# A graph network on one core: 8 of 25 gathered columns per chunk of the second convolution pass replaced by table look-ups on TensorE

## The chip, the cores and the metric

The kernel runs on 1 core of one Trainium2 chip. The metric is device time in microseconds (us) of one launch. The engines are TensorE (PE; its weight loads are listed as PEld), VectorE (DVE), ScalarE (ACT), GpSimd (POOL) and SyncE (SP). They run their own instruction streams and meet only at semaphores.

## What is computed

Four graph layers over 12500 nodes with 16 features and 400000 edges, sorted by destination. The part that the change touches is the first layer, two graph convolutions over the same edges:

```python
def gcn_conv(x, row, col, W, b, num_nodes):
    row = jnp.concatenate([row, loop]); col = jnp.concatenate([col, loop])
    h = x @ W
    deg = segment_sum(ones_like(col), col, num_segments=num_nodes)
    dinv = where(deg > 0, rsqrt(deg), 0.0)
    norm = dinv[row] * dinv[col]
    msg = norm[:, None] * h[row]
    return segment_sum(msg, col, num_segments=num_nodes) + b
h = relu(gcn_conv(x, row, col, W1, b1, N))      # first convolution pass
out = gcn_conv(h, row, col, W2, b2, N)          # second convolution pass
```

Two attention layers, a sheaf layer and two relational layers follow. Each of them also reads `table[src]` for every edge and sums over the destination.

## The kernel before

**Seven passes over the edges.** The passes are `GCN1, GCN2, GAT1, GAT2, SHEAF, REL1, REL2`. Each partition holds 3125 consecutive edges, so one "column" is 128 edges, one per partition. A pass walks 125 chunks of `C = 25` columns, in a loop of 25 turns of `NB = 5` buffers. Between the passes stand short node stages: matrix products over all nodes (`linear`), sums (`summed`), and the writing of the next table to DRAM.

**One chunk.** GpSimd issues one indirect DMA per column (L500): 128 rows of the DRAM table, picked by `idx_chunk`, land in `work`. So a chunk costs 25 gathers and a pass 3125. VectorE waits for a chunk's 25 gathers, then runs a segmented running sum over the 25 columns: one scan (L1101) per feature, 16 in the second pass, and 24 in the first. It then hands GpSimd the indices of the chunk that will use this buffer five chunks later (L1092), and SyncE stores the running sums to DRAM (L442). After the last chunk GpSimd gathers each node's last running sum (L559).

**What sets the order.** Every engine's order is the program's. GpSimd may be up to five chunks ahead, because five buffers exist. `s_idx` lets it go, `s_got_early` counts what has landed, `s_run` and `s_kept` guard the store.

**The first pass has more in it.** VectorE also makes one-hots of source ids, which TensorE multiplies and adds up to count how often each node is a source (`count_step` and `count`, L686). A node number is split into `lo` (low 7 bits) and `hi` (the rest, 0 to 97), kept as bf16 in `lo_all` and `hi_all`.

**Where a node's row stands in SBUF.** Before a pass the table is in `node_rows`: partition = `lo`, and 98 blocks of 16 floats in `hi` order, 1568 floats wide. In the second pass TensorE has nothing to do.

Of the kernel before, what the change touches and what calls it, by code (L numbers as in the profile page):

```python
# [30 lines left out]
F32 = mybir.dt.float32  # L31
BF16 = mybir.dt.bfloat16
I32 = mybir.dt.int32
ALU = mybir.AluOpType
# [24 lines left out]
ACC_LOADS = [4, 4, 4, 2]  # L59
PAIR_OF = [0, 1, 0, 1, 2]  # L60
ACC_TILES = [25, 25, 24, 24]
SLOPE = 0.2
# [21 lines left out]

def build_kernel(nc, A, out):
    ctx = ExitStack()
    with ctx:
        def sb(name, shape, dt=F32):
            return ctx.enter_context(nc.sbuf_tensor(name, shape, dt))  # L90

        def sem(name):
            return ctx.enter_context(nc.semaphore(name))

        def dram(name, shape, dt=F32):
            return nc.dram_tensor(name, shape, dt, kind="Internal").ap()
# [7 lines left out]
        running = [dram(f"running{k}", (EDGES, w)) for k, w in enumerate(RUN_W)]  # L104
        spread_rows = {k: dram(f"spread{k}", (EDGES + P, n)) for k, n in SPREAD.items()}
        acc_tables = [dram(f"acc{c}", (ROWS + P, 16)) for c in range(ADDED)]

# [27 lines left out]
        iota_row = sb("iota_row", [P, P])  # L135
        iota_bf = sb("iota_bf", [P, P], BF16)
        iota_p = sb("iota_p", [P, 1])
        spare_edge = sb("spare_edge", [P, 1])
# [80 lines left out]
        hist_hi = [h[:, HC * P:HC * (P + NT)].rearrange("p (c n) -> p c n", n=NT) for h in hist_onehots]  # L219
        type_onehot = piece(C * REL).rearrange("p (c r) -> p c r", r=REL)  # L220

        soff[0] = 0
# [28 lines left out]

        ps = [ctx.enter_context(nc.psum_tensor(f"ps{i}", [P, 1024], F32)) for i in range(4)]
        ps_T, ps_Y, ps_hist, ps_misc = ps
        acc_parts = [ps_T[:, 0:400], ps_T[:, 512:912], ps_misc[:, 0:384], ps_misc[:, 512:896]]
# [52 lines left out]
        s_msg = sem("s_msg")  # L307
        s_vec = sem("s_vec")
        s_q_ready = sem("s_q_ready")
        s_q_used = sem("s_q_used")  # L310
# [58 lines left out]
        def _(sp):  # L369
# [60 lines left out]
            for b in range(NB):  # L430
                sp.sem_inc(s_kept[b], 16)

            def table(n, dst, src):
# [3 lines left out]
            def keep_running(k):  # L437
                kept = running[k].rearrange("(p j) w -> p j w", p=P)
                with sp.Fori(0, NIT) as i:
                    for b in range(NB):  # L440
                        sp.wait_ge(s_run[b], i + (NIT * k + 1))
                        sp.dma_start(kept[:, bass.ds((i * NB + b) * C, C), :],  # L442
                                     run_view(b, RUN_W[k])).then_inc(s_kept[b], 16)
# [41 lines left out]
        def _(pool):  # L485
# [82 lines left out]
        def _(act):  # L568
# [17 lines left out]
            def load_spread(k, b, i):  # L586
# [4 lines left out]
                              ).then_inc(s_spread_in[b], 16)  # L591

            def spread_landed(k):
                act.wait_ge(s_spread_out, N_ENDS * SCATTERED[k])
# [44 lines left out]
            linear(16)  # L639
            linear(32)  # L640
            node_function(small[:, 1, :], small[:, 0, :], ACT.Sqrt)
            linear(16)
# [30 lines left out]
        def _(pe):  # L673
# [5 lines left out]
            def count(kh, turns, before):  # L679
                pe.wait_ge(s_hist_zero, kh + 1)  # L680
                nc.tensor.matmul(ps_hist[:, 0:NT], zero_bf[:, 0:P], zero_bf[:, 0:NT], start=True, stop=False, skip_group_check=True)
                with pe.Fori(0, turns) as i:
                    for b in range(NB):
# [13 lines left out]
            def linear(fi, fo, w):  # L697
# [25 lines left out]
                product(0, NG - 2)  # L723
                product(1, NG - 1)

            def extras(w):
# [109 lines left out]
            for b in range(NB):  # L836
                pe.sem_inc(s_hist_used[b], 1)
            pe.sem_inc(s_lin_taken, 2)
            count(0, SAMPLES // C, 0)
            single(ps_misc[:, 0:NT], upto[:, :], small[:, 0, :])  # L840
# [6 lines left out]
            linear(16, 32, w_gcn1[:, :])  # L847
            linear(32, 16, w_gcn2[:, :])
            extras(RUN_W[GCN2])
            linear(16, 6, w_att1[:, :])  # L850
# [20 lines left out]
        def _(v):  # L871
# [240 lines left out]
            def spread_values(k, b, i, into=None):  # L1112
# [11 lines left out]
                return sv  # L1124

            def edge_chunk(k, i, b):
# [4 lines left out]
                V.tensor_copy(same_c[:, :], same[:, at_c])  # L1131
                then(ts(start_c[:, :], same[:, at_c], -1.0, 1.0, ALU.mult, ALU.add))
# [14 lines left out]
                if k < LATER:  # L1147
                    v.wait_ge(s_got_early[b], (i + (NIT * k + 1)) * (16 * C))
                else:
                    v.wait_ge(s_got_later[b], (i + (NIT * (k - LATER) + 1)) * (16 * C))  # L1150
                v.wait_ge(s_kept[b], (i + (NIT * k + 1)) * 16)
# [3 lines left out]
                elif k == GCN2:  # L1155
                    last = scans(k, b, 16, same_c[:, :], rows)
                elif k in (REL1, REL2):
# [195 lines left out]
            def edge_pass(k, meanwhile=None):  # L1353
# [5 lines left out]
                if meanwhile:  # L1359
                    meanwhile()  # L1360
                if k == REL1:
                    then(V.tensor_copy(lanes_c[:, 0:REL], iota_row[:, 0:REL]))
# [29 lines left out]
            V.tensor_copy(lanes_c, iota_row[:, :])  # L1392
            ts(ident[:, :], iota_row[:, :], iota_p[:, 0:1], None, ALU.is_equal)
            ts(upto[:, :], iota_row[:, :], iota_p[:, 0:1], None, ALU.is_ge)
            ts(below[:, :], iota_row[:, :], iota_p[:, 0:1], None, ALU.is_lt)
# [89 lines left out]
            v.sem_inc(s_rows_ready, 1)  # L1485
            edge_pass(GCN2)
            total = summed(GCN2)
# [110 lines left out]
```

## Time and profile before

| | |
|---|---|
| time, median of 3 runs | 34456.51 us (34424.16 to 34474.83) |
| profiled execution | 34466.59 us, span 34464.7 us |
| busy: GpSimd | 26049.0 us (76%) |
| busy: VectorE | 13237.0 us (38%) |
| busy: TensorE matmul / weight load | 8695.8 us (25%) / 6511.6 us (19%) |
| mean granted TensorE clock | 0.637 |

### The profile page before, as it was taken

What the parts mean: (1) busy time and instruction counts of PE and PEld (TensorE: products, weight loads), DVE (VectorE), ACT (ScalarE), POOL (GpSimd) and SP (SyncE); (2) the same over time, 40 slices, a digit from 0 to 9 for tenths busy, and PEclk for the clock granted to TensorE, in tenths of its full rate; (3) what the DMA queues carried; (4) which work ended last, traced back from release to release, by engine and by line L of the source; (5) the groups of instructions that cost most, each with busy time, mean ns of one, the idle gap of its engine ahead of it and who ended that gap; (6) DMA issues with size and microseconds to landing.
All of it is one profiled execution on the core that took longest, in us unless ns stands there. A gap on an engine that the chain in (4) does not pass through costs nothing.

```text
span 34464.7 us, 172454 instructions
## 1 busy us (share of the span) xinstructions
PE 8695.8 (25%) x38093; PEld 6511.6 (19%) x38093; DVE 13237.0 (38%) x43255; ACT 956.3 (3%) x1694; POOL 26049.0 (76%) x24811
## 2 busy tenths in 40 slices
PE   0000100000000010000078888888883000010000
PEld 0000100000000010000056666666662000010000
DVE  3333311101444432222267777777774333311111
ACT  0000000000000000000000000000000000000000
POOL 7777777776777757777688888888886777767777
PEclk9999955555555555555577777878775555555555
DMA  1111111110111111111111111111111111111111
GB/s 36 39 35 27 16 13 13 13 13 11 31 33 32 33 24 25 29 28 29 22 12 11 12 12 11 12 11 12 12 11 45 29 30 29 29 20 13 13 13 13
DMA packets 1253899, 735.39 MB, mean 21 GB/s; under 512 B 709702, under 2 KB 1178998, under 8 KB 1248886
## 3 DMA queue, kind: packets, MB, share of 16 engines
q0 software_dynamic: 989760, 273.11, 11.0%
q1 hardware_dynamic: 185286, 350.16, 2.8%
q10 hardware_dynamic: 78192, 104.20, 1.0%
q8 instruction: 305, 5.00, 0.1%
q14 instruction: 356, 2.92, 0.0%
HBM read 319.29 MB, written 406.50 MB: 21 GB/s over the span
## 4 chain that ended last, share of the span: by engine, by line
POOL 74%; issue 22%; PE 2%; DVE 1%; DMA 0%; POOLq 0%; ACT 0%; DVEq 0%; SPq 0%
POOL work L500 63%; POOL acc L516 9%; POOL ends L559 2%; PE ps L713 1%; POOL spread L527 1%; PE ps L706 1%; POOL node_rows L494 0%; DVE ends L888 0%; DVE scratch L888 0%; DVE work L888 0%; PE ps L801 0%; DVE work L1101 0%; PE ps L788 0%; PE ps L757 0%; DMA ends<-running,end_idx 0%
## 5 line engine op out<-in xcount | busy, mean ns | idle before, releaser
L500 POOL DMA_INDIRECT work<-table,idx_chunk x15625 | 15905.8, 1018 | 4793.5 <-issue 4759.4
L500 POOL DMA_INDIRECT work<-rel_table,idx_chunk x6250 | 5901.5, 944 | 1985.5 <-issue 1903.6
L801 PE MATMUL ps<-ends,node_rows 128*128 128x400 f32 (+1 forms) x11000 | 3934.8, 510 | 196.8 <-DVE ends L1274 196.8
L1101 DVE TENSOR_TENSOR_SCAN work<-ps,work 128x25 f32<-128x25 f32 x10000 | 1664.3, 248 | 5871.5 <-DMA work<-table,idx_chunk 3079.4
L516 POOL DMA_INDIRECT acc<-add_rows,add_idx x1750 | 3096.1, 1769 | 560.1 <-issue 532.9
L731 PE MATMUL ps<-stage,onehot_p 128*128 128x112 f32 (+4 forms) x196 | 100.2, 615 | 11785.3 <-DVE stage L888 11785.3
L1274 DVE SCALAR_TENSOR_TENSOR ends<-iota_row,scratch 128x1568 f32<-128x1568 f32 x1375 | 2523.8, 1851 | 696.0 <-PE ps L801 676.5
L888 DVE TENSOR_TENSOR work<-work,ps 128x200 f32<-128x200 f32 (+3 forms) x625 | 291.8, 467 | 5805.0 <-DMA work<-rel_table,idx_chunk 5782.3
L801 PEld LDWEIGHTS ps<-ends,node_rows 128*128 128x128 f32 x11000 | 2100.0, 198 | 1720.8 <-DVE ends L1274 350.5
L731 PEld LDWEIGHTS ps<-stage,onehot_p 128*128 128x128 f32 x196 | 48.8, 310 | 11834.4 <-DVE stage L888 11834.4
L695 PE MATMUL ps<-ident,wide 128*128 128x128 f32 x10 | 4.0, 501 | 8107.2 <-DVEq L916 8107.2
L888 DVE TENSOR_TENSOR scratch<-work 128x75 f32<-128x75 f32 (+1 forms) x750 | 132.3, 204 | 4700.3 <-DMA work<-table,idx_chunk 4691.8
L1101 DVE TENSOR_TENSOR_SCAN work<-scratch,work,ps 128x25 f32<-128x25 f32 x10500 | 1679.0, 243 | 8.9
L695 PEld LDWEIGHTS ps<-ident,wide 128*128 128x128 f32 x10 | 2.5, 311 | 8108.3 <-DVEq L916 8108.3
L757 PE MATMUL ps<-node_rows,w_refl 128*128 128x128 f32 (+1 forms) x6250 | 1328.8, 377 | 97.9 <-ACT scratch L621 97.7
L686 PE MATMUL ps<-scratch 128*128 128x98 bf16 x3250 | 383.2, 279 | 3532.2 <-DVE scratch L888 3532.2
L757 PEld LDWEIGHTS ps<-node_rows,w_refl 128*128 128x128 f32 (+1 forms) x6250 | 1199.9, 279 | 276.0 <-ACT scratch L621 128.7
L767 PEld LDWEIGHTS ps<-w_refl,scratch 128*128 128x128 f32 x6250 | 1091.6, 258 | 48.0
L767 PE MATMUL ps<-w_refl,scratch 128*128 128x32 f32 x6250 | 1070.3, 322 | 0.0
L888 DVE TENSOR_TENSOR scratch<-scratch 128x14 f32<-128x14 f32 x1255 | 967.5, 787 | 49.2 <-DVE scratch L888 1.2
L686 PEld LDWEIGHTS ps<-scratch 128*128 128x128 bf16 x3250 | 244.5, 131 | 3670.9 <-DVE scratch L888 3670.9
L888 DVE TENSOR_TENSOR scratch<-weight_lohi,ps 128x640 bf16<-128x640 f32 (+1 forms) x1300 | 860.0, 734 | 26.7 <-DVE scratch L888 26.2
(245 smaller groups left out, 11897.3 us busy)
## 6 DMA issues: line engine op xcount, KB each, us to landing
work<-table,idx_chunk POOLq DMA_INDIRECT x15625, 2.4
work<-rel_table,idx_chunk POOLq DMA_INDIRECT x6250, 2.4
running<-work SPq DMA_DIRECT2D x125, 675.0 KB, 3.1
running<-work SPq DMA_DIRECT2D x375, 200.0 KB, 1.9
running<-work SPq DMA_DIRECT2D x125, 425.0 KB, 2.7
running<-work SPq DMA_DIRECT2D x125, 400.0 KB, 2.4
spread<-ends ACTq DMA_DIRECT2D x29, 1563.0 KB
running<-work SPq DMA_DIRECT2D x125, 300.0 KB, 2.2
```

Source lines behind the costliest of these rows:

```text
L500: pool.indirect_dma_start(rows[:, c, :], None, gathered[k], bass.IndirectOffsetOnAxis(ap=idx_chunk[b][:, c:c + 1], axis=0)).then_inc((s_go ...
L516: pool.indirect_dma_start(acc_tables[c], bass.IndirectOffsetOnAxis(ap=add_idx[b][:, c:c + 1], axis=0), add_rows[b][:, c, :], None, compute ...
L527: pool.indirect_dma_start(spread_rows[k], bass.IndirectOffsetOnAxis(ap=start_idx[:, t:t + 1], axis=0), src[:, t, at_lane:at_lane + n], Non ...
L559: pool.indirect_dma_start(nodes(ends, w)[:, t, :], None, running[k], bass.IndirectOffsetOnAxis(ap=end_idx[:, t:t + 1], axis=0)).then_inc(s ...
L686: last = nc.tensor.matmul(ps_hist[:, 0:NT], hist_lo[b][:, c, :], hist_hi[b][:, c, :], start=False, stop=False, skip_group_check=True)
L706: last = nc.tensor.transpose(ps_lin_T[u][0:fi, t * P:(t + 1) * P], stages[u][:, t, 0:fi], ident[:, :])
L757: last = nc.tensor.matmul(ps_hidden[:, u * P:(u + 1) * P], w_refl1[0:kk, u, :], pair_T[0:kk, g * P:(g + 1) * P], start=True, stop=True)
L767: last = nc.tensor.matmul(ps_Y[:, 32 * col:32 * col + 32], hidden[g % 2][:, u * P:(u + 1) * P], w_refl2[:, :], start=True, stop=True)
L801: last = nc.tensor.matmul(part, lo_hot[:, q * P:(q + 1) * P], src_product[q % 2][:, at:at + n], start=False, stop=False, skip_group_check= ...
L888: return V.tensor_tensor(o, a, b, op)
L1101: last = V.tensor_tensor_scan(cur[:, :, start + f], carry_on, values[:, :, f], prev[:, C - 1, start + f:start + f + 1], ALU.mult, ALU.add)
L1274: V.scalar_tensor_tensor(src_product[q % 2].rearrange("p (t f) -> p t f", f=16), bc_last(iota_row[:, 0:NT], 16), hi_c[:, q:q + 1], bc_mid( ...
```

## The change

1. In the second convolution pass GpSimd gathers only the first 17 columns of each chunk (`FETCHED = 17`). The last 8 (`LOOKED`) are looked up on TensorE: from three bf16 parts of the table in SBUF, whose sum is the fp32 value, multiplied by the one-hot of `lo`. A product with `hi` one-hots and the matrix `elsewhere` adds 2^100 to every block but the wanted one. VectorE takes the minimum over the 98 blocks (`take_found`).
2. The one-hots (`sel`) are made in the first pass. TensorE spreads 8 columns of `lo` and 8 of `hi` over the partitions (16 small matmuls), VectorE compares them with the partition number in 4 instructions (`make_selectors`), and SyncE stores 512 KB per chunk to DRAM. In the second pass ScalarE's queue loads them back, up to five chunks ahead.
3. VectorE splits the table into its parts once at the start of the second pass (`split_table`).
4. PSUM is declared as two tensors of 2048 floats instead of four of 1024. The looked-up columns alternate between the halves, so `same` of the chunk is copied to SBUF (`same_sb`) in this pass.

```diff
+LOOKED = 8
+FETCHED = C - LOOKED
+SEL = 2 * LOOKED * P
 # SyncE, keep_running
+                        if k == GCN1:
+                            sp.wait_ge(s_sel_made, i * NB + (b + 1))
+                            sp.dma_start(sel_dram...[bass.ds(i * NB + b, 1), :, :]..., sel_made[PAIR_OF[b]]).then_inc(s_sel_stored[b], 16)
 # GpSimd
-                fetch_columns(k, b, range(C))
+                fetch_columns(k, b, range(fetched_of(k)))
 # ScalarE, before the second pass
+            def load_selectors():
+                for b in range(NB):
+                    act.wait_ge(s_sel_stored[b], 16 * (NIT + 1))
+                with act.Fori(0, NIT) as i:
+                    for b in range(NB):
+                        act.wait_ge(s_found, (i * NB + b) * LOOKED + LOOKED)
+                        act.dma_start(sel_in[b], sel_dram...).then_inc(s_sel_in[b], 16)
 # TensorE, first pass, ahead of a chunk's counting
+                        for w in range(4):
+                            pe.wait_ge(s_sel_read, i * 4 + (w + 1))
+                            of = lo_all if w < 2 else hi_all
+                            for q in range(4):
+                                col = of[:, bass.ds(i * C + (FETCHED + w % 2 * 4 + q), 1)]
+                                last = nc.tensor.matmul(ps_wide[w][:, q * P:(q + 1) * P], col.to_broadcast([P, P]), ident_bf[:, :], start=True, stop=True)
+                            last.then_inc(s_sel_wide, 1)
 # TensorE, second pass
+            def look_up():
+                pe.wait_ge(s_parts, 1)
+                with pe.Fori(0, NIT) as i:
+                    for b in range(NB):
+                        pe.wait_ge(s_sel_in[b], i * 16 + 16)
+                        for q in range(LOOKED):
+                            found = ps_found[q % 2]
+                            lo_T = sel_in[b][:, q * P:(q + 1) * P]
+                            hi_T = sel_in[b][0:NT, (LOOKED + q) * P:(LOOKED + q + 1) * P]
+                            pe.wait_ge(s_found_taken, (i * NB + b) * LOOKED + (q + 1))
+                            for o, n in found_parts:          # 512, 512, 512, 32
+                                nc.tensor.matmul(found[:, o:o + n], hi_T, elsewhere[0:NT, o:o + n], start=True, stop=False)
+                            for part in table_parts:          # 3 parts
+                                for o, n in found_parts:
+                                    last = nc.tensor.matmul(found[:, o:o + n], lo_T, part[:, o:o + n], start=False, stop=part is table_parts[2])
+                            last.then_inc(s_found, 1)
 # VectorE
+            def make_selectors(i, b):
+                c = i * NB + b
+                made = sel_made[PAIR_OF[b]]
+                ...
+                for w in range(4):
+                    v.wait_ge(s_sel_wide, c * 4 + (w + 1))
+                    then(ts(made[:, w * 512:(w + 1) * 512], ps_wide[w], iota_p[:, 0:1], None, ALU.is_equal))
+                    v.sem_inc(s_sel_read, 1)
+                v.sem_inc(s_sel_made, 1)
+            def take_found(c, rows):
+                for q in range(LOOKED):
+                    v.wait_ge(s_found, c * LOOKED + (NB * LOOKED + q + 1))
+                    then(V.tensor_reduce(rows[:, FETCHED + q, 0:16], ps_found[q % 2].rearrange("p (t f) -> p f t", f=16), AX.X, ALU.min))
+                    v.sem_inc(s_found_taken, 1)
 # edge_chunk
+                if k == GCN2:
+                    then(V.tensor_copy(same_sb[:, :], same[:, at_c]))
+                    take_found(c, rows)
                 if k == GCN1:
+                    make_selectors(i, b)
                     count_step(c, SAMPLES // C)
-            edge_pass(GCN2)
+            edge_pass(GCN2, lambda: split_table(node_rows[:, 0:NT * 16]))
```

**VectorE, one chunk of the second pass, before** (a scan is printed as SCALAR_TENSOR_TENSOR; `work` holds gathered rows and running sums):

```order
L1131 COPY ps<-same 128x25
L893 TENSOR_SCALAR ps<-same 128x25
L1148 ISA
L1151 REGISTER_ALU
L1101 SCALAR_TENSOR_TENSOR work<-ps,work 128x25 x16
L1092 ISA
L1092 COPY idx_chunk<-row_of_src 128x25
```

and in the changed kernel, from the last two of the eight reduces to the first of the next chunk:

```order
L1231 TENSOR_REDUCE work<-ps 128x16
L1230 REGISTER_ALU
L1231 TENSOR_REDUCE work<-ps 128x16
L1261 ISA
L1262 ISA
L1179 SCALAR_TENSOR_TENSOR work<-same_sb,work 128x25 x16
L1170 ISA
L1170 COPY idx_chunk<-row_of_src 128x25
L1240 ISA
L1240 COPY same_sb<-same 128x25
L1230 ISA
L1231 TENSOR_REDUCE work<-ps 128x16
```

Eight reduces over PSUM (128x1568 read, 128x16 written) now stand ahead of the 16 scans and of the hand-over of the indices.

**TensorE, between the node stage and the end of the second pass, before:**

```order
L706 MATMUL ps<-ident,stage 32x128 x7
L713 MATMUL ps<-w_gcn,staged_T 128x16 x14
L729 UNCONDITIONAL_BRANCH
L729 ISA
L731 MATMUL ps<-stage,onehot_p 128x112
```

and in the changed kernel, of which the shown look-up repeats 8 times a chunk (`scratch` holds the table parts, `ends` the loaded one-hots):

```order
L764 MATMUL ps<-ident,stage 32x128 x7
L771 MATMUL ps<-w_gcn,staged_T 128x16 x14
L786 UNCONDITIONAL_BRANCH
L786 ISA
L793 ISA
L795 MATMUL ps<-scratch,ends 128x512 x3
L795 MATMUL ps<-scratch,ends 128x32
L798 MATMUL ps<-scratch,ends 128x512 x3
L798 MATMUL ps<-scratch,ends 128x32
```

TensorE, which only waited in this pass, now has 16 matmuls for each looked-up column.

**VectorE, one chunk of the first pass, before:**

```order
L893 TENSOR_SCALAR ps<-same 128x25
L888 REGISTER_ALU
L888 TENSOR_TENSOR scratch<-etype,ps 128x200
L1107 REGISTER_ALU
L888 REGISTER_ALU
L888 TENSOR_TENSOR scratch<-weight_lohi,ps 128x640
```

and in the changed kernel:

```order
L966 TENSOR_TENSOR scratch<-etype,ps 128x200
L1208 ISA
L1210 ISA
L970 TENSOR_SCALAR scratch<-ps,iota_p 128x512
L1210 REGISTER_ALU
L970 TENSOR_SCALAR scratch<-ps,iota_p 128x512
L1210 REGISTER_ALU
```

The four 128x512 comparisons stand between the one-hot of the edge type and the counting one-hots; before, nothing stood between them.

## Rows read from the trace of the kernel before

**Rows 1.** Page, part 4: the chain that ended last, by engine.
```profile
POOL 74%; issue 22%; PE 2%; DVE 1%; DMA 0%; POOLq 0%; ACT 0%; DVEq 0%; SPq 0%
```

**Rows 2.** Stretches in first, second, third pass: length, busy per engine (count), PEclk, DMA.
```profile
2000.00:3000.00 1000.00, 94.33 (x800) 60.20 (x800) 365.07 (x1216) 0.00 (x0) 756.21 (x801) 1.00 0.15 30
...
6000.00:7000.00 1000.00, 0.00 (x0) 0.00 (x0) 99.30 (x608) 0.00 (x0) 756.01 (x802) 0.50 0.11 13
...
14000.00:15000.00 1000.00, 0.00 (x0) 0.00 (x0) 283.37 (x1568) 6.91 (x32) 756.11 (x801) 0.50 0.18 28
```

**Rows 3.** Groups by form, second pass: busy us, mean ns, idle before.
```profile
L500 POOL DMA_INDIRECT work<-table,idx_chunk x3109 | 2935.4, 944 | 960.3 <-issue 946.8 <-DVE idx_chunk L1092 13.5
L1101 DVE TENSOR_TENSOR_SCAN work<-ps,work 128x25 f32<-128x25 f32 x1984 | 332.3, 247 | 3444.5 <-issue 2755.3 <-DMA work<-table,idx_chunk 689.1
```

**Rows 4.** Groups by form, first pass.
```profile
L500 POOL DMA_INDIRECT work<-table,idx_chunk x3125 | 2950.7, 944 | 972.2 <-issue 951.7 <-DVE idx_chunk L1092 20.5
L888 DVE TENSOR_TENSOR scratch<-weight_lohi,ps 128x640 bf16<-128x640 f32 x625 | 508.0, 813 | 26.2 <-DVE scratch L888 26.2
...
L686 PE MATMUL ps<-scratch 128*128 128x98 bf16 x3125 | 368.4, 279 | 3513.4 <-DVE scratch L888 3513.4
```

**Rows 5.** Timeline, second pass, one chunk's end: start us, length us, what.
```profile
6013.19 2.68 DVE L1101 TENSOR_TENSOR_SCAN work<-ps,work 128x25 f32<-128x25 f32 x16 [27.79 <-issue]
6013.26 0.94 POOL L500 DMA_INDIRECT work<-table,idx_chunk  x1 [0.30 <-issue]
6014.51 0.94 POOL L500 DMA_INDIRECT work<-table,idx_chunk  x1 [0.30 <-issue]
...
6016.11 0.18 DVE L1092 COPY idx_chunk<-row_of_src 128x25 int32 x1 [0.25 <-DVE work L1101]
```

**Rows 6.** Chain in order of time: the second pass's first and last pieces.
```profile
4388.47 0.99 POOL work L500
...
8292.16 2.69 DVE work L1101 x16
...
8297.81 0.96 POOL ends L559
```

**Rows 7.** Groups by form, whole run: a PSUM read and two reduces.
```profile
L888 DVE TENSOR_TENSOR ends<-ps,scratch 128x512 f32<-128x512 f32 x375 | 259.3, 692 | 403.4 <-PE ps L778 403.4
...
L1245 DVE TENSOR_REDUCE scratch<-scratch 128x50 f32<-128x800 f32 x125 | 122.0, 976 | 0.0
...
L1540 DVE TENSOR_REDUCE scratch<-work 128x1568 f32<-128x6272 f32 x3 | 32.3, 10770 | 0.1
```

**Rows 8.** Timeline, TensorE, sheaf pass at clock 1.00.
```profile
20002.32 0.98 PE L767 MATMUL ps<-w_refl,scratch 128*128 128x32 f32 x8
...
20026.67 10.80 PE L801 MATMUL ps<-ends,node_rows 128*128 128x400 f32 x32 [0.70 <-DVE ends L1274]
```

**Rows 9.** Stretches of 1 us, sheaf pass and a later node stage (columns as rows 2).
```profile
20040.00:20041.00 1.00, 0.00 (x0) 0.00 (x0) 0.29 (x1) 0.00 (x0) 0.70 (x2) 0.63 0.00 0
...
20071.00:20072.00 1.00, 1.00 (x4) 0.59 (x4) 0.22 (x1) 0.00 (x0) 0.69 (x2) 1.00 0.05 2
...
26241.00:26242.00 1.00, 1.00 (x5) 0.68 (x4) 0.11 (x1) 0.57 (x1) 0.00 (x0) 0.50 0.00 0
```

**Rows 10.** Timeline, TensorE: the first 400-wide matmuls before 20071, and 26241.
```profile
20068.72 3.60 PE L801 MATMUL ps<-ends,node_rows 128*128 128x400 f32 x7
...
26241.32 2.07 PE L713 MATMUL ps<-w_rel,staged_T 16*128 16x128 f32 x8
```

**Rows 11.** Timeline, sheaf pass: VectorE and the GpSimd DMA beside it, two pairs.
```profile
20016.85 1.85 DVE L1274 SCALAR_TENSOR_TENSOR ends<-iota_row,scratch 128x1568 f32<-128x1568 f32 x1 [1.19 <-PE ps L801]
...
20017.73 1.78 POOL L500 DMA_INDIRECT work<-table,idx_chunk  x1 [0.30 <-issue]
...
20048.51 1.54 POOL L516 DMA_INDIRECT acc<-add_rows,add_idx  x1 [0.30 <-issue]
20048.63 0.99 DVE L1244 TENSOR_REDUCE scratch<-scratch 128x50 f32<-128x800 f32 x1
```

**Rows 12.** Page, part 6: the largest store per chunk, KB, us to landing.
```profile
running<-work SPq DMA_DIRECT2D x125, 675.0 KB, 3.1
```

More of the change, by code:

```diff
@@ L83, with fetched_of, fetched_before @@
 N_LOADS = 28
+def fetched_of(k):
+    return FETCHED if k == GCN2 else C
+def fetched_before(k):
+    first = 0 if k < SHEAF else SHEAF
+    return 16 * NIT * sum(fetched_of(j) for j in range(first, k))
 def build_kernel(nc, A, out):
@@ L220, in build_kernel @@
         type_onehot = piece(C * REL).rearrange("p (c r) -> p c r", r=REL)
+        sel_made = [piece(SEL // 2).bitcast(BF16) for _ in range(3)]
+        soff[0] = 0
+        elsewhere = piece(NT * 8).bitcast(BF16)
+        table_parts = [piece(NT * 8).bitcast(BF16) for _ in range(3)]
+        table_left = piece(NT * 16)
+        sel_in = [ends[:, b * (SEL // 2):(b + 1) * (SEL // 2)].bitcast(BF16) for b in range(NB)]
         soff[0] = 0
@@ L249, in build_kernel @@
         earlier = node_rows[:, DIRECT * P:(DIRECT + 4) * P]
[L252 to L253 removed]
+        ps = [ctx.enter_context(nc.psum_tensor(f"ps{i}", [P, 2048], F32)) for i in range(2)]
+        ps_T, ps_Y, ps_hist, ps_misc = [ps[i // 2][:, (i % 2) * 1024:(i % 2 + 1) * 1024] for i in range(4)]
+        ps_found = [ps[u][:, 0:NT * 16] for u in range(2)]
+        found_parts = [(o, min(512, NT * 16 - o)) for o in range(0, NT * 16, 512)]
+        ps_wide = [ps_T[:, 0:512], ps_Y[:, 0:512], ps_misc[:, 0:512], ps_misc[:, 512:1024]]
         acc_parts = [ps_T[:, 0:400], ps_T[:, 512:912], ps_misc[:, 0:384], ps_misc[:, 512:896]]
@@ L308, in build_kernel @@
         s_vec = sem("s_vec")
+        s_sel_wide = sem("s_sel_wide")
+        s_sel_read = sem("s_sel_read")
+        s_sel_made = sem("s_sel_made")
+        s_sel_stored = [sem(f"s_sel_stored{b}") for b in range(NB)]
+        s_sel_in = [sem(f"s_sel_in{b}") for b in range(NB)]
+        s_parts = sem("s_parts")
+        s_found = sem("s_found")
+        s_found_taken = sem("s_found_taken")
         s_q_ready = sem("s_q_ready")
@@ L682, in count @@
                 with pe.Fori(0, turns) as i:
+                    if kh == 1:
+                        for w in range(4):
[3 more added lines that the diff above has]
+                                col = of[:, bass.ds(i * C + (FETCHED + w % 2 * 4 + q), 1)]
+                                last = nc.tensor.matmul(ps_wide[w][:, q * P:(q + 1) * P], col.to_broadcast([P, P]), ident_bf[:, :],
+                                                        start=True, stop=True)
+                            last.then_inc(s_sel_wide, 1)
                     for b in range(NB):
@@ L724, in linear @@
                 product(1, NG - 1)
+            def look_up():
[12 more added lines that the diff above has]
+                                for o, n in found_parts:
+                                    last = nc.tensor.matmul(found[:, o:o + n], lo_T, part[:, o:o + n], start=False,
+                                                            stop=part is table_parts[2])
+                            last.then_inc(s_found, 1)
             def extras(w):
@@ L1124, in spread_values, with split_table @@
                 return sv
+            def make_selectors(i, b):
+                c = i * NB + b
+                made = sel_made[PAIR_OF[b]]
+                before, turn = [(2, -1), (3, -1), (0, 0), (1, 0), (4, -1)][b]
+                v.wait_ge(s_sel_stored[before], i * 16 + 16 * (turn + 2))
+                for w in range(4):
[3 more added lines that the diff above has]
+                v.sem_inc(s_sel_made, 1)
+            def split_table(rows):
+                left = table_left
+                then(ts(elsewhere[0:NT, :].rearrange("p (t f) -> p t f", f=16), bc_last(iota_row[0:NT, 0:NT], 16), iota_p[0:NT, 0:1], -NOT_HERE,
+                        ALU.is_equal, ALU.mult))
+                then(ts(elsewhere[0:NT, :], elsewhere[0:NT, :], NOT_HERE, None, ALU.add))
+                then(V.tensor_copy(table_parts[0], rows))
+                then(tt(left, rows, table_parts[0], ALU.subtract))
+                then(V.tensor_copy(table_parts[1], left))
+                then(tt(left, left, table_parts[1], ALU.subtract))
+                then(V.tensor_copy(table_parts[2], left))
+                v.sem_inc(s_parts, 1)
+                v.sem_inc(s_found_taken, 2)
+            def take_found(c, rows):
[3 more added lines that the diff above has]
+                    v.sem_inc(s_found_taken, 1)
             def edge_chunk(k, i, b):
@@ L1130, in edge_chunk @@
                 rows, run, prev = rows_view(b, f_in), run_view(b, w), run_view((b - 1) % NB, w)
-                V.tensor_copy(same_c[:, :], same[:, at_c])
-                then(ts(start_c[:, :], same[:, at_c], -1.0, 1.0, ALU.mult, ALU.add))
+                if k == GCN2:
+                    then(V.tensor_copy(same_sb[:, :], same[:, at_c]))
+                    take_found(c, rows)
+                else:
+                    V.tensor_copy(same_c[:, :], same[:, at_c])
+                    then(ts(start_c[:, :], same[:, at_c], -1.0, 1.0, ALU.mult, ALU.add))
                 if k == GCN1:
                     then(tt(type_onehot, bc_last(etype[:, at_c], REL), bc_mid(lanes_c[:, 0:REL], C), ALU.is_equal))
+                    make_selectors(i, b)
                     count_step(c, SAMPLES // C)
@@ L1155, in edge_chunk @@
                 elif k == GCN2:
-                    last = scans(k, b, 16, same_c[:, :], rows)
+                    last = scans(k, b, 16, same_sb[:, :], rows)
                 elif k in (REL1, REL2):
```

21 lines of the change are left out of this document (17 added, 4 removed).

## The prediction

> **What bounds the kernel now.** I read the chain that ended last first: 74% GpSimd and 22% "issue" between its DMAs [rows 1]. So the kernel is one long queue of indirect DMAs. Then the stretches: in the second pass 1000 us hold 99 us of VectorE, nothing of TensorE and 802 GpSimd instructions, one every 1.25 us [rows 2]. The timeline gives the step exactly: gathers start 1.25 us apart, 0.94 us of work and 0.30 us of issue [rows 5]. By form the sum of 944 ns and the 0.3 us holds for all 3109 recorded gathers of the pass, and for the 3125 of the first [rows 3, 4]. Nobody else is waited for: the scans' idle time ends with the gathers' landing, while GpSimd waits for indices only 13.5 us in the whole pass. From the first gather to the first gather of ends, the second pass takes 8297.8 - 4388.5 = 3909 us [rows 6], or 31.3 us a chunk: 25 x 1.25.
>
> **What is removed.** 8 x 125 = 1000 gathers of 1.25 us. A chunk then costs GpSimd 17 x 1.25 = 21.2 us, about 21.4 with its share of the loop's end (31.3 less 25 x 1.248 now). If nothing else were late, the pass would take 125 x 21.4 = 2680 us. Now it must be asked what is late next, and two engines have new work of just that size.
>
> **TensorE, per looked-up column.** 16 matmuls: 12 of 512 columns and 4 of 32, all bf16. No 512-wide bf16 matmul is in the trace. Two rows price it. 32 fp32 matmuls of 400 or 384 columns take 10.80 us at clock 1.00, 0.338 us each or 0.86 ns a column [rows 8]. Bf16 matmuls of 98 columns in the first pass follow one another at a pace of about 0.08 us, 0.82 ns a column (five in 0.59 us, the last one's own length 0.28 taken off [rows 4]). The clock column reads 1.00 there [rows 2], but 98 columns in 82 ns is just one column per period of 1.2 GHz, and 0.86 ns for fp32 is two periods of 2.4 GHz. I read this as one period a column for bf16, two for fp32, and take the first pass as running at the lower level whatever the column says (no change of the clock is recorded before 4257 us). So at 2.4 GHz: 12 x 512 x 0.42 = 2.58 us. The 32-wide ones are bound by loading weights: fp32 takes 0.12 us (8 in 0.98 [rows 8]), bf16 I take at half of it less the latency in the row, 0.05, so 0.20 for four. Sum 2.78 us a column at 2.4 GHz and about 5.5 at 1.2 GHz. Per chunk 22.2 or 44 us.
>
> **VectorE, per looked-up column.** A reduce over 1568 floats in PSUM. 800 floats take 976 ns, so 143 ns and 1.04 ns an element; a PSUM operand costs no more (692 ns for 512 [rows 7]). That gives 1.78 us, and with the semaphores 1.9. The other end is the reduce of 6272 floats with a wide stride: 10770 ns, 1.72 ns an element [rows 7], so 2.7 us. I take 1.8, since the two near sizes agree, and keep 2.7 as a rival. Per chunk 8 x 1.9 = 15.2 us and 3.5 us for the rest: scans 2.68 to 2.9, the copies of indices and `same` after them [rows 5]. Together 18.7 us, under GpSimd's 21.4.
>
> **How the two interlock.** There are two halves of PSUM. TensorE may start column q when VectorE has taken q-2. Within a chunk TensorE (2.78) is the slower and never waits. But at the chunk's end VectorE takes column 7, does the 3.5 us, and only then takes column 0 of the next, which has long been ready. TensorE meanwhile fills two halves and stops. So the loop of one chunk is: six columns (2 to 7) on TensorE, 6 x 2.78 = 16.7; reduce 7, 1.9; the rest, 3.5; reduce 0, 1.9; two hand-overs and the fill of the array, 0.4 (estimate). Sum 24.4 us. That is more than 21.4 of GpSimd, 22.2 of TensorE and 18.7 of VectorE alone. GpSimd is no longer the bound in this pass, it will wait for `idx_chunk`. TensorE idles some 2.2 us per chunk in that gap.
>
> **The clock.** All rests on TensorE at 1.00. In the second pass it now stands at 0.50 [rows 2]. In the sheaf pass the clock fell to 0.50 at 20040.3, after TensorE had stood still since 20037.5 [rows 8, 9], and it was back at 1.00 at 20071, 2.3 us after the first 400-wide matmuls began [rows 9, 10]. The look-ups are such wide streams, with no rest while the clock is low, since TensorE is then far behind. So the clock rises within the first columns. The gap of 2.2 us is a bit shorter than the 2.8 us after which it fell, so I expect it to fall in some chunks and be back some 2 to 3 us into the next stream, each fall costing some 1.5 to 3 us. In one chunk of four that is 0.6 us a chunk. So 25.0 us a chunk.
>
> **First pass.** Per chunk TensorE gets 16 matmuls of 128 columns (1.7 us at 0.11), VectorE 4 comparisons of 0.69 us [rows 7], SyncE one store of 512 KB. VectorE is busy 365 of 1000 us and idles 19 us of each 31 us chunk, waiting for gathers, so 3 us go beside. TensorE makes the spread columns of the next chunk while VectorE still waits. A store of 675 KB per chunk lands in 3.1 us [rows 12], and the pass with it, the third, has the same 756 us of GpSimd per 1000 and 801 instructions [rows 2]. SyncE's store of the running sums now stands behind the store of the one-hots in the same queue; it has five buffers' time. So zero, with up to 0.2 us a chunk (25 us) kept in the range. Cover: GpSimd's queue; without it this would cost the 3 us x 125 = 375 us.
>
> **Start and load.** `split_table` is 7 instructions of 1568 elements, at most 1.8 us each: 12 us ahead of the first chunk, beside the first gathers. TensorE starts only then and cold: 25 us in all before the loop is in step. ScalarE's loads of 512 KB run five chunks ahead and nothing else is in that queue; free, by the same row of 675 KB.
>
> **Sum.** Second pass 125 x 25.0 + 25 = 3150 us in place of 3909: 759 us less. 34466.6 - 759 = 33708, and the profiled execution lies 10 us above the median: **33700 us**.
>
> **A rule on who holds up GpSimd.** In the sheaf pass a gather started at 20017.73, 0.9 us before the end of a 1568-wide VectorE instruction with two SBUF inputs, and took 1.78 us in place of 0.94. A GpSimd DMA beside a reduce took 1.54, so the reduce beside it did not stretch it by much [rows 11]. The Trainium skill (SBUF — State Buffer, Who interferes with whom) says that VectorE with two SBUF inputs shares a port with GpSimd and locks it, and that `tensor_reduce` never does. By that rule, and the trace agrees in both pairs, the new reduces leave the gathers alone. If they held them up all the same, see the third rival.
>
> **Rivals.** (1) *The clock stays at 0.50, slower than before.* Place: the look-up stream of the second pass. Price: 5.5 us a column, 44 us a chunk, 5500 us for the pass, 34456 + 25 + 5500 - 3909 = **36070** . It decides from a pace of 3.9 us a column on (31.3 / 8). For it: TensorE at full occupation with 16-row matmuls stayed at 0.50 [rows 9, 10], so not every work raises the clock. Against it: the look-ups use 98 to 128 rows and are wide as the ones that raised it. 10%. (2) *The reduce is slow with its stride*: 2.7 us. Then VectorE bounds: 8 x 2.8 + 3.5 = 25.9 us, TensorE's gaps grow to over 3 us in each chunk, the clock falls in each, some 2.5 us more: 28.4 us, pass 3575, **34120**. For it: the one strided reduce in the trace; against: its inner stride is 6272 bytes, here 64. The Trainium skill (PSUM — Partial Sum Buffer, Specifications) says that PSUM lines are 8 bytes and that access that is not contiguous slows matmuls much; each read here takes another line. No run here shows that for VectorE yet. 16%. (3) *Gathers are held up by reduces*, or TensorE's weight loads are not hidden behind bf16: a gather half of the time at 1.78 us and half at 0.94 [rows 11] makes 17 x (1.36 + 0.30) = 28.2 us; 16 weight loads of 0.05 laid bare give 3.5 us a column, 28 us. Pass 3500 to 3525 and the start's 25, **34090**. 10%. (4) *Better than thought*: no fall, smaller latencies, TensorE's 22.2 us bound: 2800, **33350**. 8%. (5) *Nothing gained*: the sum of (2) and (3), over 30.7 us a chunk. 3%.
>
> **How the numbers follow.** The forecast has 52%, rival 1 10%, rival 2 16%, rival 3 10%, rival 4 8%, rival 5 3%, and 1% for a slower case that I do not see. 0.2% (69 us) is about what a measurement of this kernel tells from no change. Faster: 52 + 16 + 10 + 8 = 86%; same 3%; slower 11%. The range reaches from rival 4 to rivals 2 and 3 with their spread, 33350 to 34200, and leaves out rivals 1 and 5.
>
> **What would show it.** Right: in the second pass some 25 us between the hand-overs of indices, GpSimd waiting for `idx_chunk` some 3.5 us a chunk, TensorE over 85% busy at a clock near 0.9, reduces of 1.8 us, the other passes unchanged to a few us. Wrong: a clock of 0.50 with TensorE busy throughout; reduces of over 2 us; gathers over 0.95 us in this pass; a first pass longer than 3930 us; TensorE's pace of a 512-wide matmul other than 0.215 us.

## The result, and the profile after

| | before | after |
|---|---|---|
| median | 34465.67 us | 33631.64 us (33610.83 to 33636.7, 4 runs) |
| ratio to before | | 0.9759, 95% interval 0.9742 to 0.9776 |
| profiled execution | 34466.59 us | 33631.95 us, span 33630.1 us |
| second pass, first gather to first gather of ends | 3909 us | 7473.8 - 4393.4 = 3080 us |
| busy: GpSimd / VectorE / TensorE | 76 / 38 / 25% | 75 / 46 / 35% |

The change is 2.4% faster. 33700 us were forecast. The second pass alone is 829 us shorter, against 835 in the profiled executions as a whole; nothing else moved by more than some ten microseconds.

The stretches of 1000 us after the change (first pass, then second pass; columns as in [rows 2]):

```profile
2000.00:3000.00 1000.00, 175.64 (x1322) 114.89 (x1322) 461.24 (x1344) 0.00 (x0) 755.85 (x801) 1.00 0.19 47
```

```profile
5000.00:6000.00 1000.00, 907.62 (x5207) 416.84 (x5205) 712.23 (x1064) 0.00 (x0) 652.96 (x693) 0.97 0.16 36
```

The first row has the same GpSimd as [rows 2] before, 756 us and 801 instructions, with VectorE at 461 in place of 365 and TensorE at 176 in place of 94: the first pass swallows its new work. In the second pass GpSimd falls from 756 to 653 us. It now waits for somebody, and TensorE is busy 91%.

By form, second pass after the change (busy us, mean ns, idle before):

```profile
L539 POOL DMA_INDIRECT work<-table,idx_chunk x2125 | 2008.7, 945 | 988.7 <-issue 616.2 <-DVE idx_chunk L1170 372.5
L1231 DVE TENSOR_REDUCE work<-ps 128x16 f32<-128x1568 f32 x997 | 1785.7, 1791 | 804.9 <-PE ps L798 760.5 <-DVE work L1231 27.3
```

Against [rows 3]: a gather still takes 945 ns, and GpSimd's wait for `idx_chunk` went from 13.5 to 372.5 us. The reduce takes 1791 ns. VectorE in turn waits 760 us for TensorE.

The chain that ended last, from 4390 to 7480 us, no longer runs over GpSimd. It goes over TensorE's look-ups (L798, L795) and VectorE's reduces and scans (L1231, L1179) in turn:

```profile
by line: PE ps L798 50.8%; PE ps L795 17.8%; DVE work L1231 14.5%; DVE work L1179 11.6%; issue 2.5%; DVE same_sb L1240 0.8%; DVE idx_chunk L1170 0.4%; DVEq L1170 0.3%; DVEq L1230 0.2%; DVEq L1232 0.2%; POOL ends L598 0.2%; DMA table<-node_r
```

### The profile page after: what moved, and what is told of

Its sections match the earlier page's. It is cut to its first block, busy times and chain, and to the rows that moved or that the text cites. A ratio compares the mean times of both kernels' runs of the same rounds, so it can differ in the third digit from the quotient of the medians.

```text
span 33630.1 us, 216725 instructions
## 1 busy us (share of the span) xinstructions
PE 11797.6 (35%) x56093; PEld 8009.2 (24%) x56093; DVE 15412.3 (46%) x44638; ACT 955.5 (3%) x1694; POOL 25083.2 (75%) x23811
## 4 chain that ended last, share of the span: by engine, by line
POOL 67%; issue 20%; PE 8%; DVE 3%; DMA 0%; DVEq 0%; POOLq 0%; ACT 0%; SPq 0%
POOL work L539 55%; POOL acc L555 9%; PE ps L798 5%; POOL ends L598 2%; PE ps L795 2%; DVE work L1231 1%; PE ps L771 1%; DVE work L1179 1%; POOL spread L566 1%; PE ps L764 1%; POOL node_rows L533 0%; DVE ends L966 0%; DVE scratch L966 0%; DVE work L966 0%; PE ps L877 0%
## 5 line engine op out<-in xcount | busy, mean ns | idle before, releaser
L539 POOL DMA_INDIRECT work<-table,idx_chunk x14625 | 14948.3, 1022 | 4818.1 <-issue 4425.4
L798 PE MATMUL ps<-scratch,ends 128*128 128x512 bf16 x12000 | 2218.3, 332 | 0.0
L1179 DVE TENSOR_TENSOR_SCAN work<-ps,work 128x25 f32<-128x25 f32 x8000 | 1329.4, 249 | 1817.0 <-DMA work<-table,idx_chunk 1808.1
L1231 DVE TENSOR_REDUCE work<-ps 128x16 f32<-128x1568 f32 x1000 | 1791.1, 1791 | 807.6 <-PE ps L798 763.2
L1179 DVE TENSOR_TENSOR_SCAN work<-scratch,work,ps 128x25 f32<-128x25 f32 x10500 | 1679.1, 243 | 8.9
L798 PEld LDWEIGHTS ps<-scratch,ends 128*128 128x128 bf16 x12000 | 959.6, 97 | 1109.0 <-issue 69.2
```

The source lines that it names most:

```text
L539: pool.indirect_dma_start(rows[:, c, :], None, gathered[k], bass.IndirectOffsetOnAxis(ap=idx_chunk[b][:, c:c + 1], axis=0)).then_inc((s_go ...
L798: last = nc.tensor.matmul(found[:, o:o + n], lo_T, part[:, o:o + n], start=False, stop=part is table_parts[2])
L1179: last = V.tensor_tensor_scan(cur[:, :, start + f], carry_on, values[:, :, f], prev[:, C - 1, start + f:start + f + 1], ALU.mult, ALU.add)
L1231: then(V.tensor_reduce(rows[:, FETCHED + q, 0:16], ps_found[q % 2].rearrange("p (t f) -> p f t", f=16), AX.X, ALU.min))
```

## How one chunk goes

The timeline of TensorE and VectorE at a chunk's end (start us, length us, what; weight loads left out):

```profile
6014.71 1.79 DVE L1231 TENSOR_REDUCE work<-ps 128x16 f32<-128x1568 f32 x1 [0.90 <-PE ps L798]
...
6017.40 1.79 DVE L1231 TENSOR_REDUCE work<-ps 128x16 f32<-128x1568 f32 x1 [0.90 <-PE ps L798]
...
6019.54 2.83 DVE L1179 TENSOR_TENSOR_SCAN work<-same_sb,work 128x25 f32<-128x25 f32 x16 [0.35 <-DVE work L1231]
...
6020.57 2.17 PE L798 MATMUL ps<-scratch,ends 128*128 128x512 bf16 x12
...
6022.62 0.18 DVE L1170 COPY idx_chunk<-row_of_src 128x25 int32 x1 [0.25 <-DVE work L1179]
...
6023.07 1.79 DVE L1231 TENSOR_REDUCE work<-ps 128x16 f32<-128x1568 f32 x1
...
6024.98 1.49 PE L795 MATMUL ps<-scratch,ends 98*128 98x512 bf16 x4 [2.24 <-DVEq L1232]
```

Two reduces start 2.69 us apart: that is TensorE's time for a column, and VectorE idles 0.90 us in each. After the last one come 0.35 us, 2.83 us of scans, the copies, and the first reduce of the next chunk, which ends at 6024.86. Only then does TensorE go on, having stood 2.24 us. The indices of the next chunk come 23.8 us after these in the usual case (82 of 124 chunks, 23.85 us in the mean). The other 42 hold a fall of the clock and take 25.82 us in the mean. All together: 24.5 us.

The difference of these two means is not the price of a fall, for another term is in it. The chunk in which the loop turns, one in five, is longer by itself: 24.62 us in the three cases without a fall, against 23.82 in the 79 other chunks without one. Like compared with like, a fall of 3.4 us costs 1.56 us in an ordinary chunk (21 of them, 25.38 us) and 1.50 at the turn's end (19, 26.12 us); the two falls of 6.8 us cost 2.8 us each. Spread over all chunks, the falls are 0.54 us and the turn's end 0.15 us.

One such fall: TensorE's start after its rest, and the clock in stretches of 1 us:

```profile
5999.39 0.84 PE L795 MATMUL ps<-scratch,ends 98*128 98x512 bf16 x4 [2.64 <-DVEq L1232]
```

```profile
6000.00:6001.00 1.00, 1.00 (x7) 0.44 (x6) 1.00 (x1) 0.00 (x0) 0.88 (x1) 0.94 0.13 8
6001.00:6002.00 1.00, 1.00 (x5) 0.42 (x4) 0.28 (x1) 0.00 (x0) 0.81 (x1) 0.50 0.14 8
...
6004.00:6005.00 1.00, 1.00 (x6) 0.46 (x5) 1.00 (x1) 0.00 (x0) 0.69 (x2) 0.85 0.09 8
```

TensorE had rested 2.64 us, started again at 5999.4, and the clock fell 1.5 us later, as it already worked. It came back after 3.4 us. Rest and fall go together: of the 124 rests in this pass, the 25 of 2.5 us or more (most of them at the end of the loop's turn of five chunks) have 22 falls, the 32 of 2.2 to 2.4 us have 17, the 67 of 2.10 to 2.15 us have 3. The rest's length is not all. From the third to the ninth turn of the loop, the rest after the turn's first hand-over was 2.2 to 2.4 us and had no fall; from the tenth on it was 2.23 us and had one every time, recorded 0.2 us before TensorE started again. The Trainium skill (TensorE: Matmul & The Clock Gate, HAM oscillation) warns of kernels whose bursts and rests make the clock go up and down; the trace agrees, 42 times in this pass, with rests of 2.1 to 2.8 us where the section's example has waits of 3 to 5 us.

## The experiments

The theory: the pace of the second pass is set by a loop that runs over both engines. Six columns of TensorE, then VectorE's last reduce, scans, copies and first reduce, all in series, because there are only two halves of PSUM; falls of the clock come on top. The chief rival: TensorE's stream, falls included, is the bound by itself, 24.5 / 8 = 3.06 us a column, wherever VectorE's work stands. All runs were timed beside the kernel before, whose median was 34488.68 us beside the first four and 34429.2 us beside the last three; the ratios carry the comparison. "Period" is the mean time between two hand-overs of indices. In the two runs with the scans between the reduces the last one is left out: the last chunk has no reduces between its scans and takes 3.3 and 7.4 us.

### Selectors only

```diff
 def fetched_of(k):
-    return FETCHED if k == GCN2 else C
+    return C
-            load_selectors()
-            look_up()
-                    take_found(c, rows)
-            edge_pass(GCN2, lambda: split_table(node_rows[:, 0:NT * 16]))
+            edge_pass(GCN2)
```

> The first half of the change alone: the one-hots are made and stored in the first pass, nothing is looked up, all 25 columns of the second pass are gathered. Theory (GpSimd's queue of gathers hides all of it): the first pass keeps its 3930 us, the second its 3909, total 34466 within 15 us. Rival (the loss in the first pass is real but hidden by noise, since VectorE and SyncE's queue have 3 us more per chunk): up to 0.2 us a chunk, 34490.

Ratio 1.0002 (0.9992 to 1.0012), 34495.7 us. The first pass:

```profile
2000.00:3000.00 1000.00, 173.92 (x1312) 113.71 (x1312) 461.01 (x1345) 0.00 (x0) 756.34 (x800) 1.00 0.19 47
```

VectorE, TensorE and SyncE's queue carry the whole new work, and GpSimd goes its pace. Making the one-hots is free. The 7 us between the medians are within the interval, so the rival's 25 us can't be excluded by the time alone. The traces exclude it. From the first gather to the last, the first pass is 3907 us here and 3901 before, but in the changed kernel, with the same new work in it, it is 3900. And this run's second pass, which has no new work, is longer by as much: 3916 us against 3909. The 6 us are a difference between executions (a gather takes 2 ns more in this one) and not the selectors' price.

### Scans between the reduces

```diff
+            def gcn2_chunk(i, b, more=True):
+                then(V.tensor_copy(same_sb[:, :], same[:, at_c]))
+                for q in range(LOOKED):
+                    if more:                      # column q of the NEXT chunk
+                        v.wait_ge(s_found, c * LOOKED + (NB * LOOKED + LOOKED + q + 1))
+                        then(V.tensor_reduce(ahead[:, FETCHED + q, 0:16], ps_found[q % 2]..., AX.X, ALU.min))
+                        v.sem_inc(s_found_taken, 1)
+                    if q == 0:
+                        ...                       # waits for this chunk's gathers and store
+                    for f in (2 * q, 2 * q + 1):
+                        last = V.tensor_tensor_scan(cur[:, :, f], same_sb[:, :], rows[:, :, f], prev[:, C - 1, f:f + 1], ALU.mult, ALU.add)
+                then(last)
+                v.sem_inc(s_run[b], 1)
+                hand_indices(GCN2, b, c + NB)
```

The first chunk's eight columns are taken ahead of the loop, and the last turn is written out.

> The changed kernel with VectorE's order alone changed in the second pass: the 16 scans of a chunk stand in pairs between the 8 reduces of the next one. No work is added or left out. Theory (the loop that sets the pace is VectorE's turn at a chunk's end, in which TensorE has filled both halves and stops 2.2 us): VectorE never leaves TensorE waiting, the period is the largest of TensorE 8 x 2.69 = 21.5, GpSimd 21.45, VectorE 8 x 1.9 + 3.5 = 18.7; 21.6 us, no fall of the clock; pass 2730, total 33280 (33240 to 33330). Rival (TensorE's own stream with the clock's falls, 24.5 / 8 = 3.06 us a column, is the bound wherever the scans stand): 24.5 us a chunk, 33630.

33304.24 us, ratio 0.9653 (0.9637 to 0.9669). Period 21.60 us, pass 2718 us, no fall of the clock. A stretch, and two columns of the timeline:

```profile
5000.00:6000.00 1000.00, 991.06 (x5806) 467.40 (x5925) 840.03 (x1203) 0.00 (x0) 756.55 (x799) 1.00 0.19 40
```

```profile
6001.04 1.79 DVE L1243 TENSOR_REDUCE work<-ps 128x16 f32<-128x1568 f32 x1 [0.31 <-PE ps L798]
6001.52 2.17 PE L798 MATMUL ps<-scratch,ends 128*128 128x512 bf16 x12
6002.98 0.44 DVE L1249 TENSOR_TENSOR_SCAN work<-same_sb,work 128x25 f32<-128x25 f32 x2
6003.73 1.79 DVE L1243 TENSOR_REDUCE work<-ps 128x16 f32<-128x1568 f32 x1 [0.31 <-PE ps L798]
```

The scans stand where VectorE idled 0.9 us, TensorE is busy 99% and the clock reads 1.00. From 4500 to 7000 us 94% of the chain that ended last is TensorE's look-ups. No work left the kernel; some of it only changed its place. The rival (33630) is excluded, and with the same arithmetic this kernel is faster than both kernels of the case.

### Six columns

```diff
+USED = 6
+SKIP = LOOKED - USED
-    return FETCHED if k == GCN2 else C
+    return C - USED if k == GCN2 else C
-                        for q in range(LOOKED):
+                        for q in range(SKIP, LOOKED):
```

The counts of the semaphores follow.

> Six columns looked up in place of eight (the one-hots for eight are still made); GpSimd gathers 19. Theory: the loop of TensorE and VectorE needs 4 x 2.69 + 7.7 = 18.5 us, so GpSimd bounds again with 19 x 1.248 + 0.25 = 23.95 us; it never waits for indices; the clock falls in far more chunks, since TensorE rests 6 us in each, without cost; pass 3020, total 33570. Rival (a looked-up column costs GpSimd's queue something too, by the port or by the loads of one-hots): over 24.3 us a chunk, 33630 or more.

33556.58 us, ratio 0.9726 (0.9709 to 0.9742). Period 23.77 us, which is 19 gathers of 1.25. GpSimd is never kept waiting (`issue` is all that its waits show), at 756.38 us per 1000, and the clock falls 123 times, for 6.8 us in most, without harm. So six looked-up columns are at least as good as eight in the changed kernel (ratio 0.9726 against 0.9759): the two more columns save GpSimd 2 x 1.25 us a chunk and lose it to the loop.

### Two parts of the table

```diff
-                            for part in table_parts:
+                            for part in table_parts[0:2]:
-                                                            stop=part is table_parts[2])
+                                                            stop=part is table_parts[1])
```

> The table's third bf16 part is not multiplied, so looked-up rows have 16 bits of precision: 12 matmuls a column in place of 16. Theory: a column takes 2.02 us, the loop 6 x 2.02 + 7.7 = 19.8 us, VectorE alone 18.7, so GpSimd bounds at 21.45 us; the gap at the chunk's end grows and the clock falls in more chunks, 1.5 us each, partly hidden: 21.5 to 22 us, pass 2720 to 2780, total 33300. Rival (VectorE's reduces or the hand-overs bound, not TensorE): 24 us, 33600.

33376.73 us, ratio 0.9679 (0.9663 to 0.9695). Period 22.41 us where 21.5 to 22 were expected, and a pass of 2814 us where 2720 to 2780 were: with rests of 3.4 to 4.1 us the clock falls in 123 chunks, and their periods lie between 21.5 and 23.8 us. The one chunk without a fall took 20.0, as the loop's 19.8 says. The expected size was off by the falls. Away from the turn's end, the 49 chunks with a fall of 3.4 us take 21.64 us, so 1.65 more than the one without, and the 50 with a fall of 6.8 us take 22.76, 2.8 more; both are past GpSimd's 21.2, behind which they were to hide. The rival, 24 us, is excluded.

### One more step in the loop

```diff
                 hand_indices(k, b, c + NB)
+                if k == GCN2:
+                    then(V.tensor_reduce(small[:, 3, 0:16], table_left.rearrange("p (t f) -> p f t", f=16), AX.X, ALU.min))
```

> The changed kernel with one more reduce of 1568 floats in SBUF (1.8 us, its result is not used) on VectorE after each chunk's indices are handed over. Theory: it stands in the loop that sets the pace, so a chunk without a fall of the clock takes 23.85 + 1.85 = 25.7 us; TensorE rests 4 us, the clock falls in nearly every chunk, and a fall costs 2.0 us as it does now: 27.7 us; the pass grows by 400 us, total 34030 (33980 to 34100). Rival (falls cost nothing, chunks are long for other reasons): 25.7 us, 33780. Rival (VectorE has slack in each chunk, 19 of 24.5 us): no change, 33632.

34193.52 us, ratio 0.9931 (0.9914 to 0.9947): 29.0 us a chunk, 160 us over the forecast and outside its range. By form:

```profile
L1231 DVE TENSOR_REDUCE work<-ps 128x16 f32<-128x1568 f32 x939 | 1681.9, 1791 | 946.1 <-PE ps L798 904.2 <-DVE work L1231 25.8
...
L1302 DVE TENSOR_REDUCE small<-scratch 128x16 f32<-128x1568 f32 x117 | 322.6, 2757 | 0.0
```

The added reduce took 2.76 us and not 1.8. It is the same instruction over the same pattern (98 elements, 64 bytes apart, 16 times), once from PSUM and once from SBUF. With it and the wait behind it TensorE's rest grew from 2.11 to 4.97 us, so the loop without a fall is 23.8 + 2.9 = 26.7 us (estimate; all 124 chunks now have a fall). Half of the falls last 3.4 us, and away from the turn's end their chunks take 28.32 us, 1.6 more; the other half last 6.8 us, and their chunks take 29.48, 2.8 more. So VectorE's 7 idle us a chunk were no slack at this place, and a fall costs what it costs in the changed kernel and with two parts: 1.5 to 1.65 us when it is short, 2.8 when it is long. The 2.0 us of the expectation had the turn's end in it.

### Half the reduce

```diff
-NOT_HERE = 2.0 ** 100
+NOT_HERE = 0.0
-...ps_found[q % 2].rearrange("p (t f) -> p f t", f=16), AX.X, ALU.min))
+...ps_found[q % 2][:, 0:784].rearrange("p (t f) -> p f t", f=16), AX.X, ALU.min))
```

> The reduces read 784 of the 1568 floats, and the matrix of 2^100 is all zero, so the looked-up rows are not the table's: VectorE's reduce is 0.96 us in place of 1.79, TensorE's work is the same. Theory: two reduces stand in the loop, 2 x 0.83 less: 22.2 us without a fall, TensorE rests 0.5 us and the clock does not fall: pass 2800, total 33345. Rival (TensorE's stream at 3.06 us a column with its falls is the bound): 24.5 us, 33630. Rival (GpSimd's gathers are held up by reduces): their mean falls under 945 ns.

33322.42 us, ratio 0.9675 (0.9659 to 0.9691). Reduce and gather by form:

```profile
L539 POOL DMA_INDIRECT work<-table,idx_chunk x2120 | 2004.7, 946 | 706.2 <-issue 626.9 <-DVE idx_chunk L1170 79.4
L1231 DVE TENSOR_REDUCE work<-ps 128x16 f32<-128x784 f32 x1000 | 974.1, 974 | 1349.8 <-PE ps L798 1305.4 <-DVE work L1231 27.4
```

Period 22.4 us, no fall. TensorE's work is untouched, VectorE waits longer for it, and still the chunk is 2.1 us shorter: 1.63 from the two reduces in the loop, the rest the falls. TensorE rests 1.2 us at most. The gather keeps its 946 ns with reduces of half the length, so the reduces hold up no gather.

### Scans between the reduces, and two parts

> The scans in pairs between the reduces, and the table's third part left out (16 bits of precision in looked-up rows). Theory: with the scans spread, TensorE (8 x 2.69 = 21.5) and GpSimd (17 x 1.248 and the loop's end, 21.45) are level, so taking a quarter of TensorE's work away brings next to nothing: 21.4 us a chunk, total 33290 (33270 to 33320). TensorE's rests are short ones, 0.6 us a column, and the clock stays at 1.00. Rival (GpSimd has room, its queue waits for TensorE): 19.5 us, 33050.

The edits are those of the second and the fourth experiment. 33196.89 us, ratio 0.9639 (0.9623 to 0.9655), below the 33270 to 33320 that were expected. The pass takes 2664 us in place of 2718 and the period is 21.18 us where 21.4 were expected. A stretch, and the chain that ended last from 4500 to 7000 us:

```profile
5000.00:6000.00 1000.00, 835.11 (x4431) 360.58 (x4524) 828.73 (x1226) 0.00 (x0) 755.88 (x802) 0.98 0.16 41
```

```profile
by line: POOL work L539 74.8%; issue 25.0%; POOLq L545 0.1%; POOLq L580 0.1%
```

The chain is GpSimd's alone, and 17 gathers of 1.249 us are 21.2 us, the whole period. In the second experiment it was TensorE's, with 8 x 2.69 = 21.5 us. So the two were not quite level. GpSimd waited for no indices there either, for it may run ahead, but it stood 54 us at the pass's end until the last chunk was done; here it stands 7 us. These 47 us are most of the difference. The ratios of the two runs (0.9653 and 0.9639) are within each other's intervals, so the gain shows in the traces and not in the times. With 17 gathers a chunk there is nothing further to win, and this version pays for its little with precision.

One part of the expectation failed: the clock did not stay at 1.00 but fell 34 times, for 3.4 us each, although TensorE never rested longer than 2.6 us in the loop. Thirteen of the falls had no rest of over 2.1 us in the 8 us before them. The chain above has nothing of them, since GpSimd sets the pace.

## Why the prediction was right

**The bound before** and **what is removed**: GpSimd's pace of 1.25 us is unchanged, and it now waits 372 us, 3.0 us a chunk; 3.5 had been forecast. Two small readings are off there, and neither is in the sum. 31.3 less 25 x 1.248 is 0.1 and not 0.2, so GpSimd's own bound is 21.3 us and not 21.4 (in the third and the seventh experiment the period is that of the bare gathers, 23.77 for 19 and 21.18 for 17). And [rows 3] put only 689 of the scans' 3444 idle us down to landing gathers, the rest to "issue"; that the scans wait for gathers follows from the program's order.

**TensorE's column**: 2.69 us measured, 2.78 forecast. A 512-wide matmul starts 0.215 us after the one before it at clock 1.00, as taken, and a 32-wide one takes 0.028 us and not 0.05: 12 x 0.215 + 4 x 0.028 = 2.69. The reading of the first pass, one column per period of 1.2 GHz although the clock column said 1.00, was right. The first look-ups show it. No change of the clock is recorded before 4406.9 us, and the column says 1.00 up to there, yet the same twelve matmuls take 4.08 us before it and 2.17 after:

```profile
4402.00:4403.00 1.00, 1.00 (x5) 0.45 (x4) 0.10 (x1) 0.00 (x0) 0.69 (x2) 1.00 0.09 6
```

```profile
4402.90 4.08 PE L798 MATMUL ps<-scratch,ends 128*128 128x512 bf16 x12
...
4407.50 2.17 PE L798 MATMUL ps<-scratch,ends 128*128 128x512 bf16 x12
```

Before it the 512-wide ones start 0.427 us apart, 0.83 ns a column, which is the pace of the 98-wide ones in the first pass.

**VectorE's reduce**: 1.79 us, as taken. One row can't be split into 143 ns and 1.04 ns an element, as the prediction did, but the two lengths in PSUM bear it out: (1791 - 974) / 784 = 1.04 ns an element and 157 ns. The rest of the turn (scans, copies) was 3.9 us with its waits, 3.5 forecast.

**The interlock**: 24.4 forecast without falls, 23.82 measured. The half microsecond is six columns at 0.09 us less. The sum had no term for the end of the turn of five chunks, which is 0.15 us a chunk. Experiments 2, 5 and 6 each moved one part of the loop and moved the period with it, while TensorE's stream was the same in all three.

**The clock**: falls in one chunk of four and 0.6 us a chunk were forecast, which is some 2.4 us a fall; it was one in three, 42 of 124, at 1.6 us in the mean, 0.54 a chunk. The mechanism stands. That the size does too is partly luck, since more falls and cheaper ones make up for each other. The size of the rest was the thin place of the argument, for a few tenths decide: at 2.1 us the clock hardly ever fell, at 2.6 nearly always. With the scans in their new place, where TensorE is busy 99%, it never fell, and with the added reduce and its rests of 5 us it fell in every chunk. The seventh experiment shows that the longest rest is not the whole condition.

**First pass**: zero, as taken (first experiment, and 3900 us in the changed kernel against 3901).

**Sum**: 3150 us forecast for the second pass, 3080 measured; the 70 us are 0.5 us x 125 of the loop and 9 us of its start (16 in place of 25), and they are the difference of forecast and result.

**The rivals.** The clock did not stay low. The gathers were not held up: 945 ns. The trace before had more to say on this than its one pair in [rows 11]: of the gathers of the sheaf pass, the 137 that started during a reduce took 940 to 952 ns. The slow reduce did not come, but the fifth experiment shows how near it stood: 1.72 ns an element, the price read off the strided reduce of [rows 7], is nearly that of this pattern in SBUF (2757 / 1568 = 1.76), while the same pattern in PSUM costs 1791 / 1568 = 1.14. The argument in the prediction, that the wide inner stride made that row slow, does not hold: 64 bytes cost the same. Nor does the stride set the price by itself, for the same line with two elements per output in place of four, 6272 bytes apart as well, took 3453 ns for 3136 elements, 1.10 each. What does set it was not found. So this part of the forecast was right by luck: the looked-up rows lie in PSUM. The rule of the Trainium skill quoted there (PSUM — Partial Sum Buffer, Specifications), that access to PSUM that is not contiguous is slow, is stated for matmuls, and for this read by VectorE the measurement does not show it.

## What to carry to other kernels

When two engines pass work through two buffers, add up the consumer's whole turn between the last and the first item of a batch, not its load per batch: 3.9 us of other work in one place cost 2.3 us a chunk and the clock's falls, while with its 2.8 us of scans in pieces between the items they cost nothing. Before giving more work to a new engine, compute where the old bound takes over again; here six columns were as good as eight until that turn was broken up. A strided VectorE reduce has a different price in PSUM and in SBUF, so take its price from a row with the operand in the same memory.

## What the runs showed that was not expected

- The same strided reduce (128x16 from 128x1568, 64 bytes between the elements that are reduced) takes 1791 ns from PSUM and 2757 ns from SBUF.
- In the changed kernel a fall of TensorE's clock comes after rests of 2.6 us and hardly after rests of 2.1 us, and it can come when TensorE has already been working again for 1.5 us. It lasted 3.4 us in 40 of the 42 cases, 6.8 in two. A fall of 3.4 us costs the chunk 1.5 to 1.65 us and one of 6.8 us 2.8, a little under half of its length, in three runs. With the scans spread and two parts it fell 34 times, in part after rests of 1.8 to 2.1 us.
- The clock column reads 1.00 up to the first change that is recorded, also where the matmuls run at half the pace (4402.9 us).
- Why rests of the same length between 2.2 and 2.4 us saw a fall in half of the cases was not settled. From the tenth turn of the loop on, the falls repeat: in the chunk in which the loop turns and in the one behind it, and in no other.
